# V's block with 17 columns, five FFN1 tiles copied by VectorE, and FFN2 passes between V products and scores

**Profile.** How to read it: one execution, slowest core, us unless ns; L and a number is a source line. 1 busy time by engine, 2 the same in 40 slices (tenths; PEclk the granted TensorE clock), 3 DMA queues, 4 the chain that set the end, 5 groups by cost and what they waited for, 6 DMA issues and landing times.

```text
span 865.2 us, 17751 instructions
## 1 busy us (share of the span) xinstructions
PE 805.6 (93%) x6952; PEld 435.5 (50%) x6952; DVE 660.9 (76%) x1364; ACT 690.2 (80%) x748; POOL 261.5 (30%) x533
## 2 busy tenths in 40 slices
PE   4898999998999989999999999999899998999996
PEld 2543545555555455554545554455455555554553
DVE  6897887969868698787887688886986869872352
ACT  3687788888888888888788888888888888888884
POOL 3224233132332323233241332313243132422321
PEclk9999999999999999999999999999999999999999
DMA  6977845766657755596646774676646774612202
GB/s 220 193 172 155 225 111 158 110 164 191 147 135 152 154 175 131 132 192 134 200 107 149 167 197 133 163 102 159 208 121 162 112 181 161 158 26 49 62 1 38
DMA packets 248306, 123.41 MB, mean 143 GB/s; under 512 B 198376, under 2 KB 215328, under 8 KB 247328
## 3 DMA queue, kind: packets, MB, share of 16 engines
q1 hardware_dynamic: 245744, 121.07, 59.2%
q10 hardware_dynamic: 2480, 1.22, 0.5%
HBM read 81.30 MB, written 40.95 MB: 141 GB/s over the span
## 4 chain that ended last, share of the span: by engine, by line
PE 66%; ACT 14%; DVE 14%; issue 3%; POOL 2%; DMA 0%; DVEq 0%
PE o_ps L569 23%; PE work L612 19%; PE scores L549 13%; PE work L590 11%; ACT probs L462 7%; DVE w L767 3%; ACT L462 2%; ACT gelu L482 2%; ACT gelu L477 2%; POOL probs L454 2%; DVE xt_pair L728 1%; ACT L477 1%; DVE xt_pair L729 1%; DVE gelu L832 1%; DVE o_sb L807 1%
## 5 line engine op out<-in xcount | busy, mean ns | idle before, releaser
L462 ACT ACTIVATE probs<-scores 128x1024 f32<-128x1024 f32 x576 | 556.6, 1024 | 113.6 <-PE scores L549 113.4
L454 POOL TENSOR_SCALAR_AFFINE_SELECT probs<-probs 128x256 f32<-128x256 f32 x512 | 254.3, 518 | 583.0 <-ACT probs L462 579.8
L569 PE MATMUL o_ps<-probs,v_ones 128*32 128x512 f32 (+3 forms) x3072 | 279.3, 490 | 2.9 <-DVE o_sb L807 2.0
L549 PE MATMUL scores<-q_stack,k_stack 64*128 64x512 f16 (+3 forms) x1536 | 182.3, 327 | 21.4 <-ACT probs L462 20.9
L569 PEld LDWEIGHTS o_ps<-probs,v_ones 128*32 128x32 f32 x3072 | 83.2, 109 | 135.1 <-issue 119.7
L549 PEld LDWEIGHTS scores<-q_stack,k_stack 64*128 64x128 f16 x1536 | 58.4, 94 | 175.4 <-ACT probs L462 110.4
L807 DVE STREAM_TRANSPOSE o_sb<-o_ps 128x512 f32<-128x512 f32 x64 | 45.8, 716 | 104.0 <-PE o_ps L569 103.7
L590 PE MATMUL work<-xt_hi,w_hi 128*128 128x512 f32 x256 | 107.8, 421 | 15.3 <-DVE gelu L832 9.9
L612 PE MATMUL work<-g_hi,w_hi 64*128 64x512 f32 x512 | 107.6, 410 | 0.0
L612 PE MATMUL work<-g_hi,w_lo 64*128 64x512 f32 x512 | 107.5, 411 | 0.0
L612 PE MATMUL work<-g_lo,w_hi 64*128 64x512 f32 x512 | 106.5, 405 | 0.0
(11 more groups left out here) (70 smaller groups left out, 612.4 us busy)
## 6 DMA issues: line engine op xcount, KB each, us to landing
q_dram<-xt_pair SPq DMA_DIRECT2D x31, 512.0 KB, 5.1
q_stack<-q_dram SPq DMA_DIRECT2D x62, 256.0 KB, 4.1
k_stack<-k_dram SPq DMA_DIRECT2D x124, 128.0 KB, 4.0
w<-w1t SPq DMA_DIRECT2D x8, 1024.0 KB, 7.9
xt_w<-w2t SPq DMA_DIRECT2D x8, 1024.0 KB, 6.5
k_dram<-xt_pair SPq DMA_DIRECT2D x16, 512.0 KB, 3.2
acc<-x SPq DMA_DIRECT2D x32, 256.0 KB, 6.0
out<-acc SPq DMA_DIRECT2D x126, 64.0 KB, 2.4
```

The source lines that it names most:

```text
L454: pool.affine_select(out=blk, in_=blk, compare_op=ALU.is_ge, fill=0.0, base=0, pattern=[[0, 2], [1, P]], channel_multiplier=-1).then_inc(m ...
L462: act.activation(probs[:, slot % RING, 2 * half:2 * half + 2, :].rearrange("p h q -> p (h q)"), scores[:, half, :], ACT.Exp, scale=EXP_SCA ...
L549: last = pe.matmul(scores[:, half, h * BANK + at:h * BANK + at + n], k_stack[rows, g % 2, half, kb * P:(kb + 1) * P], q_stack[rows, g % 2, ...
L569: last = pe.matmul(o_ps[VW * j:VW * (j + 1), half, q0 % BANK:q0 % BANK + n], v_ones[:, kb, heads_of(g).start + 2 * j, :], probs[:, slot % ...
```

**Starting point.**

| | before |
|---|---|
| time, median of 3 runs | 865.55 us |
| profiled execution: its own time, its span | 866.96 us, 865.2 us |
| TensorE matmul busy | 805.6 us (93%) |
| TensorE weight load busy (beside the matmuls) | 435.5 us (50%) |
| VectorE busy | 660.9 us (76%) |
| ScalarE busy | 690.2 us (80%) |
| GpSimd busy | 261.5 us (30%) |
| granted TensorE clock | 0.996 of full |
| V products (L569) | 279.3 us busy, 3072 instructions |
| scores (L549) | 182.3 us busy |
| one VectorE copy of an FFN1 tile (L832) | 686 ns |
| one FFN2 pass in the timeline (L612) | starts 0.23 us behind the one before |

**Reference program.**

```python
xn = (x - mean(x)) / sqrt(var(x) + 1e-5)               # x: (8, 1024, 256)
q = k = v = heads(xn)                                  # (8, 16, 1024, 16)
w = softmax(causal_mask(q @ k.T / sqrt(16)))
attention = merge(w @ v)
# m1 (1024 x 256) and m2 (256 x 1024): products of rows 1 to 16 of xn, per sequence
h = xn @ W1.T + scale * (xn @ m1.T) + b1               # 1024 hidden features
h = gelu(h)                                            # exact form
ffn = h @ W2.T + scale * (h @ m2.T) + b2
out = x + attention + ffn
```

**Change tried.** V's block with its column of ones takes 17 columns a head instead of 32, so the 15 columns of zeros are gone; a V product writes 17 of its 32 output rows. VectorE copies five tiles of a chunk instead of four, and there are six gelu buffers instead of four. Four FFN2 passes (six in the first batch's first chunk) come between the V products and the scores of slot + 3, and the shares of the pairs behind them become smaller.

```diff
--- before.py
+++ after.py
@@ -20,6 +20,7 @@
 GH = 4
 GROUPS = HEADS // GH
 VW = 32
+VC = HD + 1
 QSCALE = 1024.0
 EXP_SCALE = HD ** -0.5 / QSCALE ** 2
 EPS = 1e-5
@@ -65,33 +66,38 @@
 
 
 PAIRS = SEQ // 2
+BETWEEN = {
+    3: [("ffn2", 0, 0, 4)],
+    12: [("ffn2", 1, 0, 4)],
+}
 BEHIND = {
     0: [("ffn1", 0, 0, 1)],
     1: [("ffn1", 0, 1, 2)],
     2: [("ffn1", 0, 2, MT)],
-    3: [("ffn2", 0, 0, 8)],
-    4: [("ffn2", 0, 8, 16)],
-    5: [("ffn2", 0, 16, 24)],
+    3: [("ffn2", 0, 4, 11)],
+    4: [("ffn2", 0, 11, 18)],
+    5: [("ffn2", 0, 18, 24)],
     6: [("ffn2", 0, 24, 32)],
     7: [("ffn2", 0, 32, 40)],
     8: [("ffn2", 0, 40, 48)],
     9: [("ffn1", 1, 0, 1)],
     10: [("ffn1", 1, 1, 2)],
     11: [("ffn1", 1, 2, MT)],
-    12: [("ffn2", 1, 0, 8)],
-    13: [("ffn2", 1, 8, 16)],
-    14: [("ffn2", 1, 16, 24)],
+    12: [("ffn2", 1, 4, 11)],
+    13: [("ffn2", 1, 11, 18)],
+    14: [("ffn2", 1, 18, 24)],
     15: [("ffn2", 1, 24, 32)],
     16: [("ffn2", 1, 32, 40)],
     17: [("ffn2", 1, 40, 48)],
 }
 
 FIRST_AHEAD = [("ffn1", 0, 0, 1)]
+FIRST_BETWEEN = {**BETWEEN, 1: [("ffn2", 0, 0, 6)], 3: []}
 FIRST_BEHIND = {
     **BEHIND,
     0: [("ffn1", 0, 1, MT)],
-    1: [("ffn2", 0, 0, 6)],
-    2: [("ffn2", 0, 6, 12)],
+    1: [("ffn2", 0, 6, 12)],
+    2: [],
     3: [("ffn2", 0, 12, 18)],
     4: [("ffn2", 0, 18, 24)],
     5: [("ffn2", 0, 24, 30)],
@@ -117,8 +123,8 @@
 PIECES = 4
 XT_USES = 4
 
-EARLY = (4, 4)
-GELUS = 4
+EARLY = (5, 5)
+GELUS = 6
 
 
 def early_before(b, c):
@@ -128,6 +134,11 @@
 def ahead(b, p):
 
     return FIRST_AHEAD if (b, p) == (0, 0) else ()
+
+
+def between(b, p):
+
+    return (BETWEEN if b else FIRST_BETWEEN).get(p, ())
 
 
 def behind(b, p):
@@ -147,7 +158,7 @@
     had, end = [0, 0], {}
     for b in range(B):
         for p in range(PAIRS):
-            for what, c, first, until in (*ahead(b, p), *behind(b, p)):
+            for what, c, first, until in (*ahead(b, p), *between(b, p), *behind(b, p)):
                 if what == "ffn1":
                     for m in range(first, until):
                         end[what, b, c, m] = m % 2, had[m % 2], len(end)
@@ -187,7 +198,7 @@
         q_stack = sb("q_stack", [P, 2, 2, S], FP16)
         k_stack = sb("k_stack", [P, 2, 2, S], FP16)
         probs = sb("probs", [P, RING, GH, BANK])
-        v_ones = sb("v_ones", [P, NT, HEADS, VW])
+        v_ones = sb("v_ones", [P, NT, HEADS, VC])
         xn = sb("xn", [P, NT, D])
 
         xt_w2 = sb("xt_w2", [P, DT * S])
@@ -422,8 +433,7 @@
         @block.gpsimd
         def _(pool):
             pool.memset(ident, 0.0).then_inc(ident_zero, 1)
-            pool.memset(v_ones[:, :, :, HD:HD + 1], 1.0)
-            pool.memset(v_ones[:, :, :, HD + 1:VW], 0.0).then_inc(v_ones_made, 1)
+            pool.memset(v_ones[:, :, :, HD:VC], 1.0).then_inc(v_ones_made, 1)
             pool.wait_ge(ident_zero, 1)
             pool.affine_select(out=ident, in_=ident, compare_op=ALU.not_equal, fill=1.0, base=0,
                                pattern=[[-1, P]], channel_multiplier=1).then_inc(ident_made, 1)
@@ -566,7 +576,7 @@
                     if kb == 0 and slot >= NS:
                         pe.wait_ge(o_evac[half], GROUPS * b + g)
                     for j in range(GH):
-                        last = pe.matmul(o_ps[VW * j:VW * (j + 1), half, q0 % BANK:q0 % BANK + n],
+                        last = pe.matmul(o_ps[VW * j:VW * j + VC, half, q0 % BANK:q0 % BANK + n],
                                          v_ones[:, kb, heads_of(g).start + 2 * j, :], probs[:, slot % RING, j, at:at + n],
                                          start=kb == 0, stop=True, skip_group_check=True)
                 last.then_inc(pv_done, 1)
@@ -659,6 +669,8 @@
                     if not end:
                         times_v(slot)
                         times_v(slot + 1)
+                    for _, *arg in between(b, p):
+                        ffn2(b, *arg)
                     if slot + 3 < ALL:
                         scores_of(slot + 3)
                     for what, *arg in behind(b, p):
```

**Outcome.** Change in run time: -0.23%.

The changed kernel takes 863.86 us (median of 13 runs, 862.19 to 867.32) beside 866.13 us of the kernel before in the same runs (865.32 to 867.03). The ratio is 0.9977, with a 95% interval of 0.9967 to 0.9987: about 2 us faster, where 10.7 us were forecast.

The account below looks back on a forecast made before the run. TensorE was taken to bound the kernel, 805.6 of 865.2 us busy. Gains of 5.5 (passes), 4.2 (fifth copy) and 1 us (17 columns) sum to 10.7 us, from 865.6 to 855.0 us, range 849.5 to 860.5.

Parts of the forecast that it names:

- the moved FFN2 passes: Four passes fill TensorE's waits after each FFN1 burst: 0.37 us per burst, about 5.5 us over 15 bursts.
- the fifth copy by VectorE: Frees the fifth tile's bank earlier, removing TensorE's waits for ScalarE's gelu in FFN1, 0.6 us in 8 bursts: 4.2 us.
- the 17 columns: Narrower V loads gain only at the start of 144 V product blocks, at most 0.02 us each: 1 us of 3.
- The step that failed: VectorE's 16 more copies, some 11 us, are off the path; its splits start 1 us later, still ahead of FFN2.
- The strongest way to slower: Passes delay scores, ScalarE starves 0.3 us more per burst, later splits hold FFN2 as much: near 869 us; slower 0.04.
- the first pair behind the burst: Just behind each FFN1 burst, this pair falls from 8 FFN2 passes to 7 and gives 0.23 us.
- each of the next two: The following pairs hardly shrink, 4.68 us with 8 passes to 4.61 us with 6: 0.07 us each.

**Why the prediction was wrong, and what the change did.**

The forecast was 10.7 us faster: 5.5 for the moved FFN2 passes, 4.2 for the fifth copy by VectorE, 1 for the 17 columns. Measured were about 2 us (ratio 0.9977, 0.9967 to 0.9987).

**The main cause: the fifth copy makes VectorE late for the evacuation of the V products.** VectorE runs its instructions in the order of the program. A batch's feed-forward net has two halves, chunk 0 and chunk 1, and each begins with a burst of FFN1 tiles on TensorE. In chunk 0 of every batch with another behind it, VectorE copies FFN1 tiles, splits eight tiles, computes the next batch's layer norm and only then transposes the finished bank of `o_ps` (the memory that V products are written to), which TensorE needs for its next V products. The fifth copy has to wait for the fifth tile. In batch 3 it pushed this chain back by 1.15 us, measured from ScalarE's load of gelu's table at the head of the burst, while the burst itself became 0.75 us shorter for TensorE. TensorE's waits for that transpose rose from 2.0 us (one) to 12.2 us (seven), about 1.5 us in each of batches 1 to 6 and 3.1 us in batch 0. With the rstd and first half of the normalisation moved behind the transpose, the same instructions took 850.44 us and the waits were gone. With four copies again, and all else as changed, the kernel took 857.43 us, with 1.0 us of that wait.

**The step that failed** is the sentence that VectorE's 16 copies more, some 11 us, were off the path, since its splits would start 1 us later and still be ahead of FFN2. The 1 us was right (1.15 us) and so was that FFN2 doesn't wait. But FFN2 was taken for the only work that waits for VectorE there, and the copies' delay was put at nothing. The evacuation, which stands behind the splits and the layer norm in VectorE's queue, was not looked at, although the kernel before already showed a wait for it in batch 0. The strongest way to slower that was named, that the moved passes starve ScalarE and VectorE's later splits hold FFN2, was not what happened either: the passes alone made the kernel 7.3 us faster, and no wait of FFN2 for a split is among the changed kernel's.

**The moved passes** (four FFN2 passes put where TensorE waited after a burst) were judged rightly and sized too low. Alone they gave 7.3 us, 0.49 us in each of 15 bursts, against 0.37 us forecast. The forecast had 0.23 us from the first pair behind the burst and 0.07 us from each of the next two, because a pair can't fall below about 4.61 us. The two later pairs did just that: with the passes moved alone they took 4.61 us with 7 passes and 4.60 us with 6, from 4.68 and 4.69 us with 8. The first pair was the term that was too small: it fell by 0.32 us, from 6.28 to 5.96 us. What gave the 0.09 us more was not measured apart.

**The fifth copy's own gain** was sized too low as well. It was counted as the 0.6 us that TensorE waits for ScalarE's gelu in a burst of chunk 0. The burst from one table load to the next became 0.74 us shorter (8.24 to 7.50 us), which is about 5.9 us in the eight bursts where it shows. With the evacuation out of the way the copy was worth 5.9 us (856.33 to 850.44; 5.4 us by the ratios to the kernel before). In chunk 1 it gave nothing in batch 3 (8.74 and 8.76 us), where the burst waits for a VectorE that is still busy with earlier work: with VectorE's product of m1 moved from there to a later pair the burst took 7.49 us. Where it stood in the changed kernel it cost 6.4 us: 863.86 us with it and 857.43 us without.

**17 columns** gave 1.6 us alone, where 1 us was counted and 3 us bounded it.

The parts add up to within about 1 us. Alone or with room, they give 7.3 + 5.9 + 1.6 = 14.8 us, and the kernel with all three and the layer norm moved is 865.59 - 850.44 = 15.2 us faster than the kernel before. Against that the changed kernel pays in the stretch from chunk 0's burst to chunk 1's: 44.10 us instead of 42.38 us with four copies, 1.72 us in each of six batches, so 10.3 us. Batch 0 pays about 3.4 us more: from the load of exp's table to the next of gelu's it takes 99.69 - 43.65 = 56.04 us, with four copies 97.70 - 45.03 = 52.67 us. That leaves 14.8 - 13.7 = 1.1 us, and about 2 us were measured. About 1 us of difference lies in the first burst: it took 11.70 us in the changed kernel's trace, at a granted clock of 1.00 from 36 to 39 us, and 12.68 us in the trace with four copies, where the clock was 0.51 there.

Part of batch 0's loss is TensorE's clock, which fell behind the wait of 3.1 us. The windows from 66 to 72 us, first of the changed kernel and then of the kernel before (after the length, busy time and count of TensorE's matmuls and weight loads, VectorE, ScalarE and GpSimd; the third number from the end is the granted clock):

```profile
66.00:72.00 6.00, 4.48 (x26) 2.35 (x28) 5.13 (x11) 1.94 (x2) 1.61 (x3) 0.74 0.36 39
```

```profile
66.00:72.00 6.00, 4.19 (x40) 2.04 (x44) 5.21 (x11) 2.97 (x4) 1.73 (x4) 1.00 0.85 70
```

0.74 is the mean of a stretch at the upper level of 2.4 GHz and one at the lower of 1.2 GHz. An FFN2 pass in the slow part starts 0.43 us behind the one before (69.46 and 69.89 us) instead of 0.23, so the six passes there cost an estimated 1.2 us more. The changed kernel's runs spread widely, from 862.19 us at a mean clock of 0.998 to 867.32 us at 0.990, and with the layer norm moved they lay within 0.4 us. But the kernel with m1's product moved as well has no such wait either, and its runs go from 844.35 us at 0.999 to 846.73 us at 0.996. So the wait can't be the only source of the spread, and its share was not measured.

**What to carry to other kernels.**

An instruction added to an engine with free time delays everything behind it in that engine's order. So follow its queue down to every instruction that another engine waits for, and measure the room there, not only at the direct consumer. When such an engine is late, try the order first: work that nobody waits for (here the next batch's layer norm) belongs behind the release of a bank, and moving it turned a change worth 2 us into one worth 15 us, while the same move, with another of batch 0's additions moved too, gave the kernel before only about 2 us. A wait that occurs once in a trace of repeated stages, like the 2.0 us in batch 0, is a reason to measure how little room it has in the other stages; here a delay of 1.9 us became a wait of 1.5 us in each of them.

**What the runs showed of the hardware.**

The load of a 128x17 fp32 block takes 97 ns and that of 128x32 takes 109 ns, while the matmuls behind them take the same (488 and 490 ns). So 15 columns cost 12 ns. The Trainium skill, "TensorE: Matmul & The Clock Gate", section "LDWEIGHTS (loading the stationary operand)", has a load's time grow with the columns of the block by one nanosecond for 1.2 of them. That makes 12.5 ns for 15 columns, and the trace agrees. The absolute times don't agree: for 17 columns that rule gives an estimated 14 ns, and the trace has 97 ns. An estimate from the two measured times puts some 83 ns of such a load down to a part that doesn't depend on the columns.

The clock depended on the length of a wait only loosely. Behind a wait for batch 0's evacuation the granted clock fell in the changed kernel (3.1 us, 0.74 from 66 to 72 us) and in the kernel with 17 columns and five copies but no moved passes (3.8 us, 0.82 from 66 to 72 us and 0.90 from 72 to 78 us). It stayed at 1.00 in the kernel before behind 2.02 us at the same place, but fell with the fifth copy in chunk 1 only, behind 2.06 us (0.72 from 66 to 72 us):

```profile
66.36 1.91 PE L580 MATMUL o_ps<-probs,v_ones 128*17 128x512 f32 x8 [2.06 <-DVE o_sb L820]
```

The eight V products behind that wait take 1.91 us, where the changed kernel's eight in batch 3 take 1.05 us. In the first burst the kernel before fell to 0.50 from 36 to 39 us behind a wait of 2.3 us, and the changed kernel stayed at 1.00 there with a wait of 2.6 us. These waits of like length had different ends, so a wait of some 2 to 3 us is a risk for the clock and not a fixed price.
